# Attention scores and weighted values as plain fp32 products

## What was changed

Scores, global scores and weighted values become one plain fp32 product each in place of three fp32r ones. q, k and the probabilities are kept once. v is kept in fp32 (`vf`), and for the global rows in two parts as well: ScalarE makes the high one and GpSimd the low one, from `vf`. ScalarE copies q and v out of PSUM, VectorE copies k. VectorE no longer makes a low part of the probabilities, and TensorE waits for ScalarE's copy (`pt_hi`) instead. The copy of v's window edges (`vb`) by DMA is one instead of two. The diff, cut to its core:

```diff
-BY_ACT = [u for u in UNITS if u[:2] in ("sg", "up")]
+BY_ACT = [u for u in UNITS if u[:2] in ("sg", "up") or u[0] in "qv"]
...
+                sp.dma_start(vb[0:WIN - P, :, :], vf[0:WIN - P, 1:VT, :]).then_inc(vb_ready, 16)
...
+            def values_lo(i):
+                for v, (a, b) in enumerate(V_TILES):
+                    pool.wait_ge(v_hi_done, after(i, 4, v + 1))
+                    nc.gpsimd.tensor_tensor(vp[1][:, a:b, :], vf[:, a:b, :], vp[0][:, a:b, :].bitcast(F32),
+                                            ALU.subtract).then_inc(v_lo_done, 1)
...
             def body(i, left):
+                values_lo(i - 1)
                 lows(i, 0, expert_pieces(1))
...
+            def q_copy(i, j):
+                nc.scalar.activation(qT[:, HALF:HALF + T], stage_of(f"q{j}"), ACT.Copy, scale=-SCALE)\
+                    .then_inc(stage_read_act, 1)
+            def v_copy(i, v):
+                nc.scalar.activation(vf[:, a:b, :], src, ACT.Copy).then_inc(stage_read_act, 1)
+            def v_hi(i, v):
+                nc.scalar.activation(vp[0][:, a:b, :], vf[:, a:b, :], ACT.Copy).then_inc(v_hi_done, 1)
...
-                    nc.scalar.activation(pT[0][:, n % 2, :], ps_t[:, 0:2 * P], ACT.Copy).then_inc(pt_hi, 1)
+                    nc.scalar.activation(pT[:, n % 2, :], ps_t[:, 0:2 * P], ACT.Copy).then_inc(pt_hi, 1)
...
-                    three(ps_s[:, 0:KW], [qT[m][:, HALF + s * P:HALF + (s + 1) * P] for m in range(2)],
-                          [kw[m][:, s, :] for m in range(2)], True, True).then_inc(scores_full, 1)
+                    nc.tensor.matmul(ps_s[:, 0:KW], qT[:, HALF + s * P:HALF + (s + 1) * P], kw[:, s, :],
+                                     start=True, stop=True).then_inc(scores_full, 1)
...
-                        ins = three(stage_of(u)[:, h * 512:(h + 1) * 512],
+                        ins = nc.tensor.matmul(stage_of(u)[:, h * 512:(h + 1) * 512],
+                                               qT[:, HALF * (1 - j):HALF * (1 - j) + P],
+                                               kw[:, 4 * h:4 * h + 4, HALF:HALF + P], start=True, stop=True)
...
-                    pe.wait_ge(pt_lo, after(i, NP, n))          # in transposed(n)
+                    pe.wait_ge(pt_hi, after(i, NP, n))
...
-                    three(o, [vp[m][:, t, hs] for m in range(2)], [pT[m][:, n % 2, 0:P] for m in range(2)],
-                          True, False)
-                    three(o, [vb[m][0:KB, t, hs] for m in range(2)],
-                          [pT[m][0:KB, n % 2, P:2 * P] for m in range(2)], False, True).then_inc(pv_done, 1)
+                    nc.tensor.matmul(o, vf[:, t, hs], pT[:, n % 2, 0:P], start=True, stop=False, skip_group_check=True)
+                    nc.tensor.matmul(o, vb[0:KB, t, hs], pT[0:KB, n % 2, P:2 * P], start=False, stop=True,
+                                     skip_group_check=True).then_inc(pv_done, 1)
...
+            def k_copy(i, j):
+                dve.wait_ge(stage_full, full(i, f"k{j}"))
+                for dst, src in k_windows(kw, stage_of(f"k{j}")):
+                    ins = V.tensor_copy(dst, src)
+                ins.then_inc(stage_read_dve, 1 + LATE if isinstance(i, int) and i < 0 else 1)
...
-                def probs_lo(n):
-                    dve.wait_ge(pt_hi, after(i, NP, n + 1))
-                    V.tensor_tensor(pT[1][:, n % 2, :], ps_t[:, 0:2 * P], pT[0][:, n % 2, :].bitcast(F32),
-                                    ALU.subtract).then_inc(pt_lo, 1)
```

More of the change, by code:

```diff
@@ L62 @@
 NU = len(UNITS)
-BY_ACT = [u for u in UNITS if u[:2] in ("sg", "up")]
+BY_ACT = [u for u in UNITS if u[:2] in ("sg", "up") or u[0] in "qv"]
 BY_DVE = [u for u in UNITS if u not in BY_ACT]
 NA, ND = len(BY_ACT), len(BY_DVE)
+NEXT_A, NEXT_D = 5, 1
 V_TILES = [(0, 3), (3, 5), (5, 7), (7, 9)]
@@ L162, in build @@
         xT = [s0(f"xT{n}", [P, KC, TP], F32R) for n in "hl"]
-        qT = [s0(f"qT{n}", [P, HALF + T], F32R) for n in "hl"]
-        kw = [s0(f"kw{n}", [P, NT, KW], F32R) for n in "hl"]
+        qT = s0("qT", [P, HALF + T])
+        kw = s0("kw", [P, NT, KW])
+        vf = s0("vf", [P, VT, 2 * HD])
         vp = [s0(f"vp{n}", [P, VT, 2 * HD], F32R) for n in "hl"]
-        vb = [s0(f"vb{n}", [P, NT, 2 * HD], F32R) for n in "hl"]
+        vb = s0("vb", [P, NT, 2 * HD])
         sm = s0("sm", [P, 2, KW])
@@ L178, in build @@
         og_sum = s0("og_sum", [2 * GR, 2, GLOBALS])
-        pT = [s0(f"pT{n}", [P, 2, 2 * P], F32R) for n in "hl"]
+        pT = s0("pT", [P, 2, 2 * P])
         oT = [s0(f"oT{n}", [P, 2, T], F32R) for n in "hl"]
@@ L281, in build @@
         stage_read_act = sem("stage_read_act")
-        qkv_hi = sem("qkv_hi")
+        v_hi_done = sem("v_hi_done")
+        v_lo_done = sem("v_lo_done")
         vb_ready = sem("vb_ready")
@@ L402, in _ @@
             with sp.Fori(0, PAIRS) as i:
[L405 to L412, removed]
+                sp.wait_ge(stage_read_act, read_act(i - 1, "v3"))
+                sp.dma_start(vb[0:WIN - P, :, :], vf[0:WIN - P, 1:VT, :]).then_inc(vb_ready, 16)
+                sp.dma_start(vb[WIN - P:KB, :, :],
+                             vf[HALF:HALF + GLOBALS, 0:1, :].broadcast_to([GLOBALS, NT, 2 * HD])).then_inc(vb_ready, 16)
             sp.wait_ge(w_lo, after(PAIRS - 2, NW, 7))
@@ L568, in _ @@
         def _(act):
-            for s_, per in ((qkv_hi, 8 - NEXT), (exp_done, NS), (stage_read_act, NA), (pt_hi, NP), (tanh_done, 4),
+            for s_, per in ((exp_done, NS), (stage_read_act, NA - NEXT_A), (pt_hi, NP), (tanh_done, 4),
                             (h_hi, 6), (out_hi, 3), (w_hi, 4)):
@@ L598, in next_qkv @@
                 split_hi(i, n, qkv_pieces[n])
-            def q_hi(i, j):
+            def q_copy(i, j):
                 act.wait_ge(stage_full, full(i, f"q{j}"))
                 act.wait_ge(scores_full, after(i, NS, NT * (2 - j)))
[L603 to L612, removed]
+                nc.scalar.activation(qT[:, HALF:HALF + T], stage_of(f"q{j}"), ACT.Copy, scale=-SCALE)\
+                    .then_inc(stage_read_act, 1)
+            def v_copy(i, v):
                 a, b = V_TILES[v]
@@ L617, in v_hi @@
                 src = stage_of(f"v{v}")[:, 0:(b - a) * 2 * HD].rearrange("p (t n) -> p t n", n=2 * HD)
-                nc.scalar.activation(vp[0][:, a:b, :], src, ACT.Copy).then_inc(qkv_hi, 1)
+                nc.scalar.activation(vf[:, a:b, :], src, ACT.Copy).then_inc(stage_read_act, 1)
+            def v_hi(i, v):
+                a, b = V_TILES[v]
+                act.wait_ge(stage_read_act, read_act(i, f"v{v}"))
+                nc.scalar.activation(vp[0][:, a:b, :], vf[:, a:b, :], ACT.Copy).then_inc(v_hi_done, 1)
             for n in range(3):
@@ L628, in _ @@
             act.wait_ge(zeroed, 1)
-            q_hi(-1, 0)
-            k_hi(-1, 0)
+            q_copy(-1, 0)
             act.wait_ge(scT_full, 1)
             nc.scalar.activation(scT, ps_o[0:EXPERTS, :], ACT.Copy).then_inc(scT_ready, 1)
+            for v in range(4):
+                v_copy(-1, v)
             for v in range(4):
@@ L664, in up @@
                     nc.scalar.activation(ff[:, 2], stage_of(f"up{c}{j}"), ACT.Identity,
-                                         bias=up_bias(c, j), scale=0.5).then_inc(stage_read_act, 1)
+                                         bias=up_bias(c, j), scale=0.5)\
+                        .then_inc(stage_read_act, 1 + NEXT_A if j == 1 and c == 1 and not more else 1)
                 def hidden_hi(j, c):
@@ L714, in head @@
                     if j == 0 or more:
-                        q_hi(i, 1 - j)
+                        q_copy(i, 1 - j)
                     if j == 1:
@@ L720, in head @@
                     hidden_hi(j, 1)
-                    if j == 0 or more:
-                        k_hi(i, 1 - j)
                     act.wait_ge(pv_done, after(i, NP, NT * (j + 1)))
@@ L731, in global_outputs @@
                     if more:
-                        v_hi(i, 0)
+                        v_copy(i, 0)
                     act.wait_ge(gcols_full, i + 1)
@@ L738, in global_outputs @@
                         for v in range(1, 4):
+                            v_copy(i, v)
+                        for v in range(4):
                             v_hi(i, v)
@@ L970, in _ @@
             pe.wait_ge(bias_added, 1)
+            pe.wait_ge(stage_read_act, read_act(-1, "v3"))
             def body(i, more):
@@ L983, in global_scores @@
                     for h in range(2):
-                        ins = three(stage_of(u)[:, h * 512:(h + 1) * 512],
-                                    [qT[n][:, HALF * (1 - j):HALF * (1 - j) + P] for n in range(2)],
-                                    [kw[n][:, 4 * h:4 * h + 4, HALF:HALF + P] for n in range(2)], True, True)
+                        ins = nc.tensor.matmul(stage_of(u)[:, h * 512:(h + 1) * 512],
+                                               qT[:, HALF * (1 - j):HALF * (1 - j) + P],
```

(51 more changed lines are left out.)

## The computation

```python
xn = _layernorm(x, axis=-1)
x = x + _L0_attn_ref(xn, Wq, Wk, Wv, Wo) + _L0_ffn_ref(xn, ...)   # 16 experts
...
# inside _L0_attn_ref, T = 1024
q = (hidden_states @ Wq).reshape(bsz, q_len, 16, 128).transpose(0, 2, 1, 3)   # k, v alike
local = jnp.abs(q_pos - kv_pos) < 32
glob = (q_pos < 16) | (kv_pos < 16)
mask = jnp.where(local | glob, 0.0, -jnp.inf)
scores = jnp.einsum('bhqd,bhkd->bhqk', q, k) * SCALING + mask
attn = softmax(scores, axis=-1)
out = jnp.einsum('bhqk,bhkd->bhqd', attn, v)
return out.transpose(0, 2, 1, 3).reshape(bsz, q_len, 2048) @ Wo
```

## Where the time went without the edit

| what | value |
|---|---|
| time, median of 3 | 968.54 us (967.76 to 969.03) |
| span of the profiled execution | 975.0 us |
| TensorE busy | 890.4 us (91%) |
| VectorE busy | 739.2 us (76%) |
| ScalarE busy | 436.0 us (45%) |
| GpSimd busy | 258.9 us (27%) |
| TensorE's wait for the low probabilities | 25.3 us, 16 times |
| one of VectorE's gate products (128 x 512), mean of 64 | 1.05 us |
| one of VectorE's low parts of the probabilities | 0.41 to 0.42 us |
| mean granted TensorE clock | 0.961 |

### Its profile

The page is one execution under the profiler, slowest core; times in us unless marked ns, Lnnn a source line. Parts: engine busy times, 40 slices in busy tenths (PEclk is TensorE's granted clock), DMA queues, the critical chain, the costliest instruction groups (busy, mean ns, idle before and its releaser), DMA issues.

```text
span 975.0 us, 17461 instructions
## 1 busy us (share of the span) xinstructions
PE 890.4 (91%) x5653; PEld 778.2 (80%) x5668; DVE 739.2 (76%) x1649; ACT 436.0 (45%) x929; POOL 258.9 (27%) x219
## 2 busy tenths in 40 slices
PE   4889899989998999899899989999998699888888
PEld 2678798879887988888798879888888677887877
DVE  4668858885888588778958885887688688777765
ACT  2345425552654356345525552654345254233331
POOL 6222403140314123223404140313110201243532
PEclk9989899989998999999999989999998989999999
DMA  4140130013101210320130012101300200113131
GB/s 148 39 88 11 66 55 32 11 65 54 43 0 65 54 43 13 81 57 11 64 54 32 11 65 54 43 0 42 77 2 1 78 11 1 45 45 89 44 89 44
DMA packets 25881, 44.49 MB, mean 46 GB/s; under 512 B 2912, under 2 KB 19696, under 8 KB 24832
## 3 DMA queue, kind: packets, MB, share of 16 engines
q1 hardware_dynamic: 19712, 23.20, 10.5%
q0 software_dynamic: 6144, 20.98, 6.3%
HBM read 32.63 MB, written 1.05 MB: 35 GB/s over the span
## 4 chain that ended last, share of the span: by engine, by line
PE 44%; issue 24%; DVE 18%; ACT 6%; POOL 4%; DMA 2%; DVEq 1%; ACTq 1%; SPq 0%; POOLq 0%
PE stage L877 11%; PE stage L879 10%; PE stage L878 10%; DVE pg L1484 3%; DVE ff L1502 3%; POOL edwl L559 3%; DVE sm L1458 2%; DVE pTl L1471 2%; PE ps_s L1073 2%; PE ps_o L878 2%; ACT ff L664 2%; ACT pr L644 2%; PE ps_o L879 1%; PE ps_t L1015 1%; PE ps_o L877 1%
## 5 line engine op out<-in xcount | busy, mean ns | idle before, releaser
L644 ACT ACTIVATE pr<-sm,nm 128x208 f32<-128x208 f32 x128 | 59.7, 466 | 192.6 <-DVE nm L1458 192.4
L877 PE MATMUL stage<-xTh,guwh 128*128 128x512 f32 x256 | 104.6, 409 | 3.7 <-DVE acc L1536 3.7
L500 POOL TENSOR_TENSOR guwl<-gu_raw,guwh 128x512 fp32r<-128x512 f32 x32 | 41.7, 1316 | 242.4 <-ACT guwh L585 242.3
L879 PE MATMUL stage<-xTh,guwl 128*128 128x512 f32 x256 | 101.6, 397 | 0.0
L878 PE MATMUL stage<-xTl,guwh 128*128 128x512 f32 x256 | 101.0, 395 | 0.0
L1536 DVE SCALAR_TENSOR_TENSOR acc<-stage,scores,acc 128x256 f32<-128x256 f32 x128 | 53.1, 477 | 39.6 <-PE stage L879 39.6
L514 POOL TENSOR_TENSOR hhl<-ff,hhh 128x1024 fp32r<-128x1024 f32 x16 | 38.3, 2391 | 162.7 <-ACT hhh L674 162.7
L1015 PE MATMUL ps_t<-ident,pr 128*128 128x128 f32 x256 | 50.8, 280 | 26.1 <-DVE pTl L1471 25.3
L877 PE MATMUL stage<-dnwh,hhh 128*128 128x256 f32 x256 | 74.2, 290 | 0.3
L1015 PEld LDWEIGHTS ps_t<-ident,pr 128*128 128x128 f32 x256 | 33.6, 142 | 50.5 <-DVE pTl L1471 34.1
L878 PE MATMUL stage<-dnwl,hhh 128*128 128x256 f32 x256 | 72.5, 283 | 0.0
(11 more groups left out here) (403 smaller groups left out, 3052.7 us busy)
## 6 DMA issues: line engine op xcount, KB each, us to landing
gu_raw<-in_L_ffn_gate_up_proj POOLq DMA_DIRECT2D x16, 512.0 KB, 3.7
dn_raw<-in_L_ffn_down_proj POOLq DMA_DIRECT2D x16, 256.0 KB, 3.7
vbh<-vph SPq DMA_DIRECT2D x8, 512.0 KB, 4.6
vbl<-vpl SPq DMA_DIRECT2D x8, 512.0 KB, 7.6
eg_raw<-in_L_ffn_w_gate SPq DMA_DIRECT2D x16, 176.0 KB
eg_raw<-in_L_ffn_w_up SPq DMA_DIRECT2D x16, 176.0 KB
ed_raw<-in_L_ffn_w_down SPq DMA_DIRECT2D x16, 176.0 KB
qkv_raw<-in_L_attn_Wq POOLq DMA_DIRECT2D x8, 256.0 KB, 2.9
```

Of the source, the lines that this page charges most:

```text
L500: nc.gpsimd.tensor_tensor(piece[1], piece[2], piece[0].bitcast(F32), ALU.subtract).then_inc(w_lo, 1)
L644: nc.scalar.activation(pr[:, n % 2, 0:KW], sm[:, n % 2, :], ACT.Exp, bias=nm[:, n % 2:n % 2 + 1], scale=-1.0, accum_out=rs[:, n % 2:n % 2 ...
L877: nc.tensor.matmul(out_, a[0], b[0], start=start, stop=False, skip_group_check=True)
L879: return nc.tensor.matmul(out_, a[1], b[0], start=False, stop=stop, skip_group_check=True)
```

## Timing with the edit

New time over old: 0.9405, so faster.

The kernel takes 912.48 us, the median of four runs (909.71 to 915.76), beside 968.78 us (967.76 to 972.18) for the kernel before on the same chip. The ratio is 0.9405, with a 95% interval of 0.9372 to 0.9438. The profiled execution has a span of 909.7 us against 975.0, a difference of 65.3 us where the medians differ by 56.3: the profiled execution of before is longer than the median of its runs. What follows from the two traces is therefore a little larger than what was timed.

The account below looks back on a forecast made before the run. The prediction took TensorE to bound the eight head pairs. Up to 45 us of idle time and slow clock plus 12 us of products, up to 57 us, less about 9 for collisions, gave 920 us, range 900 to 944.

Parts of the forecast that it names:

- TensorE sets the pace, VectorE reaches it in one place.: Eight head pairs: TensorE busy 91% of the span, held by VectorE only near the end of a pair's second head.
- This idle time, and the slow clock behind it, should mostly go: Second head's end, before the next transpose: 3.1 us idle plus 3.4 us lost to clock, in seven pairs, 45 us at most.
- move rather than vanish: Collisions of GpSimd with VectorE expected to persist elsewhere; about 9 us taken off the gain of up to 57 us.
- The net is 1.5 us a pair, 12 us in all.: TensorE's products in the pairs: weighted values 3.2 us less, scores 0.5 more, global scores 1.2 more a pair.
- The way to slower: Plain products costing 0.50 us at any width, and idle time staying: about 1008 us; slower given chance 0.05.
- the collision on the normalisation: In the way to slower, VectorE's collision with GpSimd lands on normalising the probabilities, so TensorE's idle time stays.
- about 40 us: TensorE work added in the way to slower if a plain product costs 0.50 us whatever its width.

## Looking back

### Why the prediction was right, and where its sum was not

The forecast was 920 us with a range of 900 to 944, and the time is 912.48. The direction and the size were right. The sum behind them was not: two terms were mis-sized in opposite directions, one was missing, and the premise that TensorE sets the pace was wrong. That the total came out so near was luck.

**The main cause.** VectorE's queue (its operations in program order) held TensorE in the heads, and the change shortened it. With VectorE's low part of the probabilities and TensorE's wait for it put back into the changed kernel, and nothing else, it took 951.75 us: 3.5% of the time before, out of the 5.95% gained, was gone. The shorter products of TensorE are a smaller part, and only in company. The runs that changed one part or another:

| weighted-value products | low part of the probabilities | q, k, v and score products | us a pair | TensorE idle a pair | time / before |
|---|---|---|---|---|---|
| long | made | as before | 89.84 | 4.12 | 1 |
| short | made | as before | 90.64 | 6.48 | 1.0058 |
| long | none | as before | 87.40 | 3.30 | 0.9825 |
| short | none | as before | 86.07 | 4.86 | 0.9697 |
| short | made | as changed | 87.47 | 5.38 | 0.9759 |
| long | none | as changed | 84.79 | 1.44 | 0.9527 |
| short | none | as changed | 83.04 | 2.33 | 0.9405 |

(us a pair and idle time are from the traces, both as a mean of four pairs.) Shorter products alone: no gain. The low part out alone: 17 us. Both: 29 us. With the short products the low part is worth 34 or 35 us, with the rest as changed or as before; with the long ones 17. Whether it holds TensorE by the wait alone or also by its time on VectorE is not settled: a subtraction put back on VectorE with nobody waiting for it cost nearly the whole gain (968.8 us), but single ones took up to 2.64 us, where the true one never took more than 0.43.

The step from 0.9697 to 0.9405, about 28 us, belongs to the rest of the change, the copies of q, k and v and the form of the score products. It is nearly the same in all three pairs of rows that allow it (1.0058 to 0.9759, 0.9825 to 0.9527, 0.9697 to 0.9405), so it is half of the gain. No run takes that part apart. In the traces it is 3.0 us a pair, of which 2.5 is idle time, 1.2 of it at the global rows (3.4 against 2.2 us), where the low part of q (1.2 us) is out of VectorE's queue. VectorE is busy 66.2 us a pair before this step and 60.8 behind it, TensorE 81.2 and 80.7. Another 10 us come by the end of the first pair. That VectorE's shorter queue is the cause here too is likely by these numbers, but not shown.

**"TensorE sets the pace, VectorE reaches it in one place."** This step failed. TensorE was busy 91% of the span, but with four products a tile instead of six, some 28 us less work, the kernel before took 978.5 instead of 972.4 us; the wait for the low part grew from 25.3 to 41.0 us. A high busy share was no proof that the engine's work is the limit.

**"This idle time, and the slow clock behind it, should mostly go", 45 us at most.** These were seven pairs with 3.1 us of idle time and 3.4 of slow clock each. Half right. The idle time at the tiles' transposes went, from 25.3 to 1.3 us, for the reason given: the transpose no longer stood behind the gate product that GpSimd holds up. But the hold-up itself stayed, 5.21 us for two gate products, and the next thing that TensorE needs from VectorE's queue, the global rows' low part, became late: 15.0 us in eight waits, with 0.55 of the clock for the 3.6 us behind one of them. Nor did the slow clock follow every idle time before, as the 3.4 us a pair suppose: in one pair TensorE idled 3.15 us, and the clock then stayed at 1.00. The two lines are from the kernel before, the product that ended this wait, and the busy time of each engine from 394 to 397 us with granted clock, DMA share and GB/s behind it.

```profile
393.07 0.44 PE L1015 MATMUL ps_t<-ident,pr 128*128 128x128 f32 x2 [3.15 <-DVE pTl L1471]
```

```profile
394.00:397.00 3.00, 3.00 (x21) 2.28 (x20) 3.00 (x6) 1.55 (x3) 1.44 (x2) 1.00 0.34 96
```

A pair became 6.80 us shorter: 1.79 of idle time, and 5.01 of busy time, of which the products explain 3.7; the remaining 1.3 is put down to the slow clock, and the pairs' mean clocks, 0.97 before and 0.99 after, fit that. In seven pairs idle time and clock gave 7 x 3.1 = 22 us, half of the 45. That the rest was still on the path is shown by a run: with the global rows' low part moved ahead of three operations in VectorE's queue the changed kernel took 897.68 us, 15 us less in medians and 1.8% of the time before by the ratios. The 9 us taken off for collisions that "move rather than vanish" were the right thought, and too few.

**"The net is 1.5 us a pair, 12 us in all."** Mis-sized. The price of a plain product came from products with 16 rows of operands, and from a group's whole time with its last one's tail, at 1.95 ns a column. From start to start that group took 1.92 us, still 0.48 for 256 columns; why those products are dearer than the heads' no run shows. Measured in the heads: 0.225 us at 128 columns (forecast 0.25), 0.35 at 208 (0.40), 0.86 at 512 (1.00). So the scores became no dearer, and the net is 3.7 us a pair, 29 us of TensorE's time in all. That it paid at all hung on VectorE: putting the length of the weighted-value products back into the changed kernel cost 12 to 14 us (926.17 us), not 28. The Trainium skill, FP8 and Floating Point Precision, section TensorE Precision Notes, says that a true fp32 product is four passes through the array. An estimate by that, 4 x 512 columns at 2.4 GHz, is 0.85 us, and the trace agrees with its 0.86.

**The first pair was left out.** It is done 15.7 us earlier, 8.9 more than a later pair gains. Before, TensorE waited 3.29 us there for the second of two copies of v's window edges by DMA, and the 5.15 us behind it ran at 0.50 of the clock; after, this wait is not in the trace. No run isolates it. But it is not the whole: with the low part of the probabilities put back alone the first pair ended 9.0 us later (122.9 against 113.9 us), though the wait for the DMA was not there.

**The way to slower** needed a plain product that costs 0.50 us at any width, and the collision on the normalisation. The product costs 0.225 us at 128 columns, and in the changed kernel TensorE waited for the normalised tile once, 1.3 us. Its "about 40 us" was also too low by its own prices: 32 x 0.15 + 16 x 0.13 - 4 x 0.20 = 6.1 us a pair, 49 in all.

So 45 + 12 - 9 = 48 us was forecast. The traces show 22 us of idle time and slow clock in seven pairs, 29 of products in eight, and the first pair's other 12 (15.7 - 3.7): 63 of the 65 us between the two traces, with 56.3 timed. This says where TensorE's time went, not why: with the low part kept, shorter products gave nothing. The total was right because the missing gain at one term and the surplus at the others offset each other, and nothing in the forecast made them do so.

### What to carry to other kernels

Before a cost is taken off the busiest engine, look whether another engine's queue ends at the same time: shorten the busy engine's work alone in an experiment, and if it turns into waits, the queue is the limit. When one operation in a queue is held up, all that stands behind it is late; freeing one consumer moves the idle time to the next one in that queue, so follow the queue to the end of the stretch and price what remains there. An operation on the critical queue that can be placed ahead of the held-up one is worth moving: moving three lines gave 15 to 17 us here.

### What the runs showed of the hardware

- A split (fp32r) product did not get cheaper below 256 columns: six of 128 columns took 0.70 us, 0.117 each, and ones of 256 columns start 0.11 to 0.12 us apart (283.98, 284.09, 284.21). A plain product is two records, and its price follows the columns: 0.225 us at 128, 0.86 at 512. So one plain product is cheaper than three split ones at 128 columns, about equal at 208 (0.35 against 0.37), and dearer at 512 (0.86 against 0.70).
- A subtraction on VectorE with one operand in PSUM took 0.41 to 0.43 us in all 128 cases, also while GpSimd subtracted; one of the same size with both operands in SBUF took up to 2.64 us. The gate product, with both in SBUF, took 0.69 us in the median and was held over two of GpSimd's subtractions in a row (3.49 us), two gate products over three (5.21 us). The Trainium skill, SBUF — State Buffer, section Who interferes with whom, says that a VectorE instruction with two SBUF inputs contends with a GpSimd instruction that reads SBUF, and one with at most one such input, outside the two-port modes, does not. The traces agree.
- The same idle time of TensorE did not always bring the slow clock. After six waits of 2.18 us in the changed kernel the granted clock fell three times (to 0.55 for 3.6 us in one) and stayed at 1.00 three times; before, it fell behind five of six waits of 3.10 to 3.17 us, and stayed at 1.00 behind the one that ended at 393.07 us.
